# Pair chunks reordered by arrival, half 1 in three gather lots, layer 1 in 256-column pieces

### What does this kernel compute?

```python
e = jnp.stack([tbl_0[ids[:, 0]], ..., tbl_38[ids[:, 38]]], axis=1)   # (512, 39, 64)
s = jnp.sum(e, axis=-1)
z = s[:, _ROW] * s[:, _COL]                                          # (512, 741), all pairs i < j
h = jnp.concatenate([z, dense_ctx], axis=1)                          # (512, 757)
h = jnp.maximum(h @ W_top1 + b_top1, 0.0)                            # (512, 512)
h = jnp.maximum(h @ W_top2 + b_top2, 0.0)                            # (512, 256)
y = h @ W_top3                                                       # (512, 1)
```

### Which lines change?

Group 6 has two fields and group 7 four, and the chunks are put together by the step at which their fields arrive. Half 0 takes chunks 2 to 5 in two steps of two chunks, before half 1 starts on them; there are seven stages in place of six. The lots of half 1 hold 5, 2 and 3 large fields (before 3, 4 and 3). Layer 1 runs in pieces of 256 columns, and lookups, collections, placings and selections stand between pieces; 13 of the 14 fills `add_zeros` go. ScalarE sums the gathered rows of tile 1 and one small field of group 7, and no longer sums half of the former group 7.

```diff
-GROUP_SIZE = [4, 4, 4, 3, 4, 4, 4, 2]
+GROUP_SIZE = [4, 4, 4, 3, 4, 4, 2, 4]
+SPLITS = [(0, 2), (2, 4), (4, 6), (6, 7), (7, 8)]
-LATE_FIELDS = [(0, 3), (3, 7), (7, 10)]
-CHUNK_PAIRS = [105, 128, 128, 128, 128, 124]
+LATE_FIELDS = [(0, 5), (5, 7), (7, NL)]
+CHUNK_PAIRS = [105, 128, 128, 126, 128, 126]
...
-        when[f] = 0 if g < 4 else 1 if g < 6 else 2
+        when[f] = (0, 0, 0, 0, 1, 1, 2, 4)[g]
     for n, f in enumerate(LARGE):
-        when[f] = 3 + n
+        when[f] = 2 if n < 5 else 3 if n < 7 else 5
...
-STEPS = [((0,), 0, BATCH, 0), ((1,), 0, BATCH, 1), ((2,), 0, BATCH, 2), ((3,), 0, BATCH, 3), ((4, 5), 0, HALF, 3),
-         ((4,), HALF, HALF, 4), ((5,), HALF, HALF, 5)]
-STAGES = 6
+STEPS = [((0,), 0, BATCH, 0), ((1,), 0, BATCH, 1), ((2, 3), 0, HALF, 2), ((4, 5), 0, HALF, 3), ((2,), HALF, HALF, 4),
+         ((3, 4), HALF, HALF, 5), ((5,), HALF, HALF, 6)]
+STAGES = 7
...
         def look(g):
-            return look_ps[:, :] if g % 2 == 0 else pair_ps[:, 1, :]
+            return pair_ps[:, 1, :] if g in (1, 3, 5) else look_ps[:, :]
...
             load_selectors(0, 0, 1)
-            load_tables(7, 0)
             load_tables(5, 0)
             load_tables(5, 1)
             load_w1(0)
-            load_selectors(1, 1, 3)
             load_tables(6, 0)
             load_tables(6, 1)
+            load_selectors(1, 1, 4)
+            load_w1(1)
+            load_tables(7, 0)
             load_tables(7, 1)
-            load_w1(1)
-            load_w1(2)
-            load_selectors(2, 3, CHUNKS)
-            for c in range(3, CHUNKS):
+            load_selectors(2, 4, CHUNKS)
+            for c in range(2, CHUNKS):
                 load_w1(c)
...
+            def sum_large(n0, n1):
+                act.wait_ge(rows_gathered[0][1], NL * 16)
+                for n in range(n0, n1):
+                    rows = gathered[:, 1, n, :]
+                    last = nc.scalar.activation(rows, rows, ACT.Copy, accum_out=large_sums[:, 1, n:n + 1])
+                last.then_inc(scalar_sums, 1)
+            def sum_field(f):
+                act.wait_ge(tables_loaded[GROUPS - 1][0], 16)
+                for c in range(BLOCKS[SMALL[f]]):
+                    rows = tables_sb[:, FIRST_BLOCK[f] + c, :]
+                    last = nc.scalar.activation(rows, rows, ACT.Copy, accum_out=row_sums[:, f, c:c + 1])
                 last.then_inc(scalar_sums, 1)
...
-            sum_rows(BY_SCALAR)
+            sum_large(0, 7)
             copy_small_sums(1, 6)
+            sum_large(7, 9)
             copy_left(1)
-            copy_small_sums(2, 8)
+            sum_large(9, NL)
+            sum_field(NS - 4)
+            copy_large_sums(2)
             copy_left(2)
-            copy_large_sums(3)
+            copy_small_sums(3, 8)
             copy_left(3)
-            copy_left(4)
+            copy_large_sums(4)
             relu1(0, 0)
             relu1(0, 2)
-            copy_large_sums(4)
-            copy_left(5)
+            copy_left(4)
+            copy_large_sums(5)
             relu2(0, 0)
             relu2(0, 1)
-            copy_large_sums(5)
+            copy_left(5)
+            copy_large_sums(6)
             copy_left(6)
...
-                    for m in range(HIDDEN1 // P):
-                        if n == 5:
+                    for m in (2, 3, 0, 1) if n == 0 else range(HIDDEN1 // P):
+                        if n == 0:
+                            pe.wait_ge(units_evicted, len(UNITS) - 1 if m >= 2 else len(UNITS))
+                        if n == 4 and i < 4:
                             pe.wait_ge(h1_ready[0][m], 1)
-                        last = nc.tensor.matmul(h1_ps[:, m, at:at + w], w1_sb[0:rows, c, m * P:(m + 1) * P],
-                                                z[0:rows, c, at:at + w], start=(c == 0), stop=(c == CHUNKS - 1),
-                                                skip_group_check=True)
...
+                        for b in range(at, at + w, HALF):
+                            last = nc.tensor.matmul(h1_ps[:, m, b:b + HALF], w1_sb[0:rows, c, m * P:(m + 1) * P],
+                                                    z[0:rows, c, b:b + HALF], start=(c == 0 and b == at), stop=(c == CHUNKS - 1),
+                                                    skip_group_check=True)
+                            if c == CHUNKS - 1:
+                                last.then_inc(layer1_done[at // HALF], 1)
+                            between(i)
+                            i += 1
...
-            lookups(4)
-            lookups(5)
-            pe.wait_ge(units_evicted, len(UNITS))
             pe.wait_ge(dense_loaded, 16)
-            pe.wait_ge(sel_loaded[1], 16)
-            layer1(0, lambda i: i == 0 and (collect(4), collect(5)) or i == 2 and select(1))
-            add_zeros(2)
-            layer1(1, lambda i: i == 0 and (lookups(6), lookups(7)) or i == 2 and (collect(6), collect(7)))
-            select(2)
-            add_zeros(4)
-            pe.wait_ge(sel_loaded[2], 16)
-            layer1(2, lambda i: i == 0 and (place(0), place(1)) or i == 2 and select(3))
-            layer1(3, lambda i: i == 0 and select(4))
-            layer1(4)
+            layer1(0, lambda i: i == 1 and (lookups(4), lookups(5)) or i == 3 and collect(4) or i == 4 and collect(5)
+                   or i == 5 and (pe.wait_ge(sel_loaded[1], 16), select(1)))
+            lookups(6)
+            layer1(1, lambda i: i == 2 and (collect(6), place(0)) or i == 4 and select(2) or i == 7 and lookups(7))
+            layer1(2, lambda i: i == 1 and collect(7) or i == 4 and (pe.wait_ge(sel_loaded[2], 16), select(3)))
+            layer1(3, lambda i: i == 5 and place(1))
+            select(4)
             pe.wait_ge(w2_loaded, 16)
             layer2(0, 0)
+            layer2(0, 1)
             place(2)
-            layer2(0, 1)
-            select(5)
-            add_zeros(4)
-            layer1(5, lambda i: i == 2 and place(3))
+            layer1(4, lambda i: i == 1 and select(5))
             layer3(0)
-            select(6)
-            add_zeros(4)
+            layer1(5, lambda i: i == 3 and place(3) or i == 5 and select(6))
+            add_zeros(1)
             layer1(6)
...
+            def sum_rows_gathered(k):
+                n0, n1 = (0, NL) if k == 0 else LATE_FIELDS[k - 1]
+                tiles = slice(0, 1) if k == 0 else slice(2, 4)
...
+                step(nc.vector.tensor_reduce(large_sums[:, tiles, n0:n1], gathered[:, tiles, n0:n1, :], op=ALU.add,
+                                             axis=AX.X))
...
             sum_rows(5, 0)
+            sum_rows_gathered(0)
+            sum_rows(5, 1)
             multiply_pairs(0)
-            sum_rows(5, 1)
             split_rows(2)
+            sum_rows(6, 0)
             keep_block(4)
             keep_block(5)
-            sum_rows(6, 0)
             sum_rows(6, 1)
+            split_rows(3)
             multiply_pairs(1)
-            sum_rows(7, 1)
-            split_rows(3)
             keep_block(6)
+            split_large(0, (lambda: sum_fields(7, 0, NS - 3, NS - 2), lambda: None))
+            sum_fields(7, 1, NS - 2, NS)
+            split_rows(4)
+            multiply_pairs(2)
             keep_block(7)
-            sum_large(0)
-            multiply_pairs(2)
-            sum_large(1)
             multiply_pairs(3)
-            multiply_pairs(4)
-            sum_large(2)
+            sum_rows_gathered(1)
+            split_large(1)
             relu1(0, 1)
             relu1(0, 3)
+            multiply_pairs(4)
+            sum_rows_gathered(2)
+            split_large(2)
             multiply_pairs(5)
-            sum_large(3)
+            sum_rows_gathered(3)
+            split_large(3)
             multiply_pairs(6)
```

More of the change, by code:

```diff
@@ L32 @@
 ALL_BLOCKS = FIRST_BLOCK[-1]
-BY_SCALAR = GROUPS - 1
-PLACE = {f: 12 * g + SPLIT * j for g in range(GROUPS) for j, f in enumerate(SMALL[GROUP_FIRST[g]:GROUP_FIRST[g + 1]])}
-LARGE_AT = 12 * (GROUPS - 1) + SPLIT * GROUP_SIZE[-1]
+SPLITS = [(0, 2), (2, 4), (4, 6), (6, 7), (7, 8)]
+GROUP_AT = [SPLIT * f for f in GROUP_FIRST]
+PLACE = {f: GROUP_AT[g] + SPLIT * j for g in range(GROUPS) for j, f in enumerate(SMALL[GROUP_FIRST[g]:GROUP_FIRST[g + 1]])}
+LARGE_AT = GROUP_AT[-1]
 PLACE.update({f: LARGE_AT + SPLIT * n for n, f in enumerate(LARGE)})
-LATE_FIELDS = [(0, 3), (3, 7), (7, 10)]
-CHUNK_PAIRS = [105, 128, 128, 128, 128, 124]
+LATE_FIELDS = [(0, 5), (5, 7), (7, NL)]
+CHUNK_PAIRS = [105, 128, 128, 126, 128, 126]
 CHUNKS = len(CHUNK_PAIRS)
@@ L53, in chunks_of_pairs @@
         g = max(g for g in range(GROUPS) if GROUP_FIRST[g] <= n)
-        when[f] = 0 if g < 4 else 1 if g < 6 else 2
+        when[f] = (0, 0, 0, 0, 1, 1, 2, 4)[g]
     for n, f in enumerate(LARGE):
-        when[f] = 3 + n
+        when[f] = 2 if n < 5 else 3 if n < 7 else 5
     pairs = [(i, j) for i in range(NUM_FIELDS) for j in range(i + 1, NUM_FIELDS)]
-    pairs.sort(key=lambda p: max(when[p[0]], when[p[1]]))
+    pairs.sort(key=lambda pair: max(when[f] for f in pair))
```

(73 more changed lines are left out.)

### What does the profiler show before the change?

The page is one execution under the profiler, slowest core; times in us unless marked ns, Lnnn a source line. Parts: engine busy times, 40 slices in busy tenths (PEclk is TensorE's granted clock), DMA queues, the critical chain, the costliest instruction groups (busy, mean ns, idle before and its releaser), DMA issues.

```text
span 75.1 us, 822 instructions
## 1 busy us (share of the span) xinstructions
PE 62.5 (83%) x248; PEld 29.3 (39%) x251; DVE 44.9 (60%) x85; ACT 35.8 (48%) x71; POOL 38.2 (51%) x44
## 2 busy tenths in 40 slices
PE   3999577859796494599959969979999999999990
PEld 1334222222212031234222324425588857358820
DVE  5679987999999939698869663032704016024020
ACT  0766799959895999991100333113003232233201
POOL 1468686868686868686868686868000000000000
DMA  0799999999999999999611120111100000000000
GB/s 5 206 349 253 397 373 381 374 384 388 367 402 382 369 387 387 359 370 373 222 22 34 23 35 17 35 17 35 17 0 0 0 0 9 0 0 0 1 0 1
DMA packets 5930, 13.10 MB, mean 174 GB/s; under 512 B 1555, under 2 KB 2069, under 8 KB 5926
## 3 DMA queue, kind: packets, MB, share of 16 engines
q1 hardware_dynamic: 4260, 11.52, 42.9%
q0 software_dynamic: 1280, 1.31, 6.7%
q10 hardware_dynamic: 386, 0.21, 0.9%
HBM read 13.04 MB, written 0.00 MB: 174 GB/s over the span
## 4 chain that ended last, share of the span: by engine, by line
PE 47%; DVE 19%; DMA 12%; ACT 10%; SPq 5%; issue 5%; DVEq 0%
PE h_ps L457 24%; DMA tables_sb<-tables 12%; PE look_ps L470 5%; DVE row_sums L568 5%; DVE masked L586 5%; ACT left L312 4%; DVE z L605 4%; SPq L200 4%; PE pair_ps L443 3%; ACT onehot L282 3%; PE pair_ps L470 2%; PE turn_ps L470 2%; PE turn_ps L423 2%; PE look_ps L481 2%; PE look_ps L411 2%
## 5 line engine op out<-in xcount | busy, mean ns | idle before, releaser
L250 POOL DMA_INDIRECT gathered<-large,gid_sb x40 | 38.0, 951 | 14.3 <-issue 11.9
L457 PE MATMUL h_ps<-z,w_sb 128*128 128x512 f32 (+3 forms) x64 | 23.8, 500 | 1.4 <-issue 0.6
L568 DVE TENSOR_REDUCE row_sums<-tables_sb 128x16 f32<-128x1024 f32 (+3 forms) x15 | 18.7, 1256 | 1.0 <-DMA tables_sb<-tables 0.8
L282 ACT ACTIVATE onehot<-h_ps,consts_sb 128x1024 bf16<-128x1024 f32 (+1 forms) x15 | 15.5, 1082 | 2.5 <-PE h_ps L387 1.7
L457 PEld LDWEIGHTS h_ps<-z,w_sb 128*128 128x128 f32 (+2 forms) x64 | 11.3, 190 | 8.9 <-issue 4.8
L605 DVE TENSOR_TENSOR z<-pair_ps,left 128x512 f32<-128x512 f32 (+2 forms) x7 | 4.3, 615 | 14.9 <-ACT left L312 14.9
L369 PE MATMUL h_ps<-zeros 128*128 128x512 bf16 x17 | 6.5, 385 | 2.9 <-ACT onehot L282 2.6
L312 ACT ACTIVATE left<-pair_ps 128x512 f32<-128x512 f32 (+1 forms) x7 | 3.8, 537 | 9.4 <-PE pair_ps L443 9.4
L387 PE MATMUL h_ps<-slot_query,row_w 128*128 128x512 bf16 x28 | 8.2, 379 | 0.0
L369 PE MATMUL turn_ps<-zeros 128*128 128x512 bf16 x18 | 6.2, 525 | 1.2 <-DVE zeros L615 1.2
L286 ACT ACTIVATE mask<-h_ps,consts_sb 128x1024 bf16<-128x1024 f32 x4 | 4.5, 1113 | 1.0 <-PE h_ps L397 1.0
(11 more groups left out here) (53 smaller groups left out, 58.4 us busy)
## 6 DMA issues: line engine op xcount, KB each, us to landing
tables_sb<-tables SPq DMA_DIRECT2D x6, 640.0 KB, 9.5
tables_sb<-tables SPq DMA_DIRECT2D x7, 512.0 KB, 8.4
w_sb<-w SPq DMA_DIRECT2D x6, 256.0 KB, 7.0
gathered<-large,gid_sb POOLq DMA_INDIRECT x40, 2.5
tables_sb<-tables SPq DMA_DIRECT2D x2, 320.0 KB, 9.1
w_sb<-w SPq DMA_DIRECT2D x1, 512.0 KB, 5.8
rid_sb<-row_ids SPq DMA_DIRECT2D x1, 256.0 KB, 3.0
tables_sb<-tables SPq DMA_DIRECT2D x1, 256.0 KB, 9.2
```

What stands on the lines that cost most here:

```text
L250: pool.indirect_dma_start(out=gathered[:, t, n, :], out_offset=None, in_=large[n], in_offset=bass.IndirectOffsetOnAxis(ap=gid_sb[:, k:k + ...
L282: nc.scalar.activation(onehot[:, f:f + n, :], h1_ps[:, bank:bank + n, :], ACT.Relu, bias=consts_sb[:, F_ROW_BIAS:F_ROW_BIAS + 1]).then_inc ...
L457: last = nc.tensor.matmul(h1_ps[:, m, at:at + w], w1_sb[0:rows, c, m * P:(m + 1) * P], z[0:rows, c, at:at + w], start=(c == 0), stop=(c == ...
L568: step(nc.vector.tensor_reduce(row_sums[:, f0:f1, 0:blocks], tables_sb[:, a:b, :].rearrange("p (f c) d -> p f c d", c=blocks), op=ALU.add, ...
```

### What were the times without the change?

| what | value |
|---|---|
| time, median of 3 runs | 77.86 us (77.1 to 78.39) |
| profiled execution, its own time | 76.94 us |
| span of the profile | 75.1 us |
| TensorE busy | 62.5 us (83%) |
| VectorE busy | 44.9 us (60%) |
| ScalarE busy | 35.8 us (48%) |
| GpSimd busy | 38.2 us (51%) |
| chain that ended last | TensorE 47%, VectorE 19%, DMA 12%, ScalarE 10% |
| granted TensorE clock | 1.00 in every stretch from 13 to 75 us |

### What did the forecast say?

TensorE bounds the changed stretch: layer 1's start at 29.7 plus 34.3 work and 2.3 waits gives 66.3; tail 3.1 makes span 69.4, and some 2.4 between span and time gives 71.8 us, range 69.8 to 74.6.

### Faster or slower?

The kernel now needs 5.5% less time.

The changed kernel takes 72.66 us (median, 72.37 to 73.32) against 77.58 us before: a ratio of 0.9447, 95% interval 0.9383 to 0.9511. The profiled execution took 72.37 us with a span of 70.6 us, 4.5 us less than before. The experiments' ratios leave out executions more than 1.5% above the fastest of their kernel: one of four with four selections put back and two of ten without the fills, all three at a mean granted clock of 0.978, and 7 of the old kernel's 21.

What follows compares the result with a forecast made beforehand.

Steps and rivals of the forecast that it cites:

- pieces of layer 1 and layer 2 stand between each selection and its product: TensorE's order: such pieces of half 0 fill these gaps, so all fills with zeros but one go.
- 34.3 us of work: TensorE, layers 1 and 2: 21.1 us of pieces, 4 x 1.8, about 1.0, selections 2.4, lookups, collections and placings 2.6.
- 2.3 us of waits: TensorE's new waits, followed by old durations: first selection, first placing and small ones after, 2.3 us in all.
- The wait at the first selection: TensorE at the first new selection: a new wait of about 0.4 us.
- that at the first placing: TensorE at the first placing, released by VectorE's splitting of gathered sums: a wait of up to 0.9 us.
- allowance of 2.4 us between span and time: Added to the forecast span of 69.4 us to give the time of 71.8 us.
- an earlier start of layer 1: Layer 1 starts in banks 2 and 3 at 29.7, not 31.44, when the last unit but one is evicted, before lookups.
- 3.5 us of fills: TensorE between layer 1's start and layer 2's end: 13 fills with zeros cost 3.5 us; all but one go.
- Pieces of 256 columns: Layer 1: cutting 512 columns in two should cost nothing; 48 pieces at 0.44 us, 21.1 us.
- The feared side: VectorE and ScalarE's extra sums release placing and lookups late; TensorE stands some 6 us more, 78 us; slower given 0.03.
- third point: Half 0 no longer waits for late gathers; no separate size given.

### Why was the prediction right, and which step of it failed?

**The main cause.** A selection brings the factors of a chunk of pairs to PSUM; until their product is there, for the next step of layer 1, ScalarE copies and VectorE multiplies. This hand-over takes 2.0 us with the selection itself. The changed order gives TensorE pieces of layer 1 (256-column multiplications), or layers 2 and 3 of half 0, to do meanwhile. Put back behind their steps of layer 1, three selections cost 2.4 us (75.09 against 72.66 us), four took the kernel to 76.0 to 76.9 us (0.9894 of the old time, against 0.9447 for the change). And the old kernel, with two selections so covered, one placing moved ahead and the fills there left out, fell to 75.63 us (0.9767); fills alone are worth nothing (below). The prediction said that pieces of layer 1 and layer 2 stand between each selection and its product; this was right.

**The sum, right to 0.6 us between its ends.** The forecast had 34.3 us of work and 2.3 us of waits from the start of layer 1 to the end of layer 2, 36.6 us; measured were 37.2 (67.46 - 30.24). Its two terms missed in opposite directions: in the trace, where the ends of multiplications are modelled, TensorE is busy for 35.7 us of this stretch, 1.4 more than the forecast work, and idle for 1.6, 0.7 less than the forecast waits. That the sum came so close is partly luck. The wait at the first selection was put at 0.4 and measured 0.49 us, that at the first placing at up to 0.9 and measured 0.72 us. The span came out 1.2 us longer than forecast (70.6 against 69.4), half of it inside this stretch and 0.5 us because layer 1 started at 30.24 and not at 29.7. The forecast of 71.8 us stood 0.9 us under the measured 72.66; an allowance of 2.4 us between span and time, where the profiled execution showed 1.8 (72.37 - 70.6), made up for part of the miss, by luck too.

**The step that failed: an earlier start of layer 1 taken as a gain.** The prediction began its sum at 29.7 in place of 31.44, as if this 1.7 us would reach the end. It gained nothing: with lookups, units and banks in the old order the changed kernel took 72.32 us, against 72.66. In that order the lookups began at 30.22 us, the moment at which the changed order begins its first piece (30.24), so the two only change places. And layer 1's second step began at 36.75 us in the changed kernel, at 36.71 in the old one. What it waits for is the product of chunk 1, and ScalarE copied the sums that chunk 1's selection reads at 34.07 us, 0.9 us later than before. Some 0.7 us of this came from the collections, the multiplications that bring those sums together: the last one, which now stands behind the fifth piece of layer 1, ended at 33.82 us, before at 33.14. ScalarE's extra sums, which the prediction counted only as a danger, held the copy for the other 0.2 us. The total held because the sum was counted forward from the start with waits put in, and the start's gain and the waits after it went into the same total.

**Fills.** These are multiplications by zeros in TensorE's gaps. The prediction listed 3.5 us of fills among what is not work, and said that they go because work takes their place. The distinction matters: taken out of the old kernel alone they changed nothing (77.04 us, ratio 0.9998), since TensorE then stood still for as long.

**Pieces of 256 columns.** Forecast to cost nothing; with 512 columns in the first two steps the kernel took 72.38 us. Right.

**The feared side.** The prediction saw a danger in VectorE and ScalarE releasing placings and lookups late, by some 6 us. This did not come: after the first placing (0.72 us) no placing or lookup of the changed kernel has a recorded wait. The split sums of half 1's three gather lots were ready a microsecond or so ahead; the first at 48.57 us, placed at 49.74.

**Open.** The lots of half 1 were not undone alone. They and the new chunks were there in every run of the changed kernel, and no run here tells whether they give anything of their own, nor where the last 1% comes from. The prediction's third point, that half 0 no longer waits for late gathers, was not tested alone either. One candidate stands in the traces: the old kernel waited 0.76 us at 38.59 for the row sums that the lookups of its groups 6 and 7 need, and the changed kernel has no such wait after layer 1 begins.

### What carries over to other kernels?

Look at each hand-over from one engine through others and back, take its whole length (here 2.0 us), and ask what independent work the first engine can do in it; the order of instructions alone can pay more than new sizes. Fills mark such a gap; here removing them gave nothing until work took their place. An earlier start is a gain only if the next thing that the engine waits for also comes earlier: follow it to the next join.

### What did the hardware show that was not expected?

Gathers took about twice as long to land while the table loads ran. The DMA engines moved 373 GB/s from 34 to 36 us of the changed kernel and 105 from 36 to 39. The medians of the recorded landings, from issue, in us:

| gathers issued | before | changed |
|---|---|---|
| 2.8 to 19.4 us | none recorded | 5.9 |
| 28.1 to 35.6 us | 5.3 | 5.1 |
| 36.8 to 51.8 us | 2.4 | 2.5 |

The changed kernel's gathers are no slower than the old one's. (The medians over all recorded gathers, 2.5 and 3.9 us, can't be compared, as the old kernel's trace lacks the first 20 landings.) But the rows of tile 1 were summed from 40.30 us on before, and with ScalarE summing them from 32.39 us, in front of a copy that TensorE needs, a gather still under way became a wait of 1.27 us there.

In one execution with all four selections put back behind their steps, 78.07 us long, ScalarE waited 2.79 us for that gather and TensorE stood still for 2.0 us. From its page, the granted clock in 40 slices, and from its windows (PE, PEld, DVE, ACT and POOL busy, granted clock, DMA share, GB/s):

```profile
PEclk9999999999999999999559999999999999999999
```

```profile
34.00:36.00 2.00, 0.11 (x1) 0.13 (x2) 0.34 (x2) 2.00 (x16) 1.39 (x3) 1.00 1.06 378
36.00:39.00 3.00, 3.00 (x9) 1.64 (x8) 0.69 (x1) 2.75 (x21) 2.39 (x3) 0.59 0.33 102
```

After this rest two slices stand at half, 1.2 GHz, and four records of layer 1 took 1.68 us where they take 1.03 at 2.4 GHz. The Trainium skill, page "TensorE: Matmul & The Clock Gate", Part 1, says that the clock gate goes by how busy the array has been. This trace agrees: a granted clock of 0.59 after 0.11 us of work in 2 us. The fills, for their part, weren't what held the clock in the profiled execution: without them the old kernel kept a granted clock of 1.00 there through idle times of up to 1.46 us.
